# SyncE branches over the general path before it waits for the stores of the output

### What does this kernel compute?

```python
def reference(x, w1, w2, b2, sparse_mask, qweight, lut4, lut8, bias):
    attn = einsum('ds,td->st', w1, w2) * sparse_mask
    x = layernorm(x + gelu(einsum('bds,st->bdt', x, attn) + b2))
    mask = norm(x) > 64.0
    y_l = einsum('bsi,oi->bso', x, dequant_kbit(qweight, lut4, 4))
    y_h = einsum('bsi,oi->bso', x, dequant_kbit(qweight, lut8, 8))
    return layernorm(x + where(mask, y_h, y_l) + bias)
```

### What does the change do?

On SyncE the waits for the stores move into a function, `all_stored`. It is called at the start of the general path, which loads and stores the same buffers again, and once more behind the `If`, where the way past the general path arrives. The flag is read, and the branch taken, before these waits. No other engine's program is changed.

```diff
@@ -354,10 +354,13 @@
                 sp.dma_start(out[LAST * P:, half], rows[:, LAST % 4, half]).then_inc(last_stored, 16)
             sp.wait_ge(flag_made, 1)
             wanted = nc.sync.value_load(flag[0:1, 0:1], min_val=0, max_val=1)
-            for s in range(4):
-                sp.wait_ge(stored[s], 16 * (TILES // 4 - (s == LAST % 4)))
-            sp.wait_ge(last_stored, 32)
+            def all_stored():
+                for s in range(4):
+                    sp.wait_ge(stored[s], 16 * (TILES // 4 - (s == LAST % 4)))
+                sp.wait_ge(last_stored, 32)
+
             with nc.sync.If(wanted > 0):
+                all_stored()
                 for b in range(KB):
...
                 sp.wait_ge(sems["stored"], 32 * TILES + 16)
+            all_stored()
```

### What did one profiled run look like?

The page is one execution under the profiler, slowest core; times in us unless marked ns, Lnnn a source line. Parts: engine busy times, 40 slices in busy tenths (PEclk is TensorE's granted clock), DMA queues, the critical chain, the costliest instruction groups (busy, mean ns, idle before and its releaser), DMA issues.

```text
span 318.1 us, 5053 instructions
## 1 busy us (share of the span) xinstructions
PE 297.5 (94%) x1907; PEld 259.5 (82%) x1907; DVE 195.4 (61%) x349; ACT 183.2 (58%) x244; POOL 116.0 (36%) x179
## 2 busy tenths in 40 slices
PE   7699879999999999999999999999999999999960
PEld 3587666676677899999999999999998888888860
DVE  1668899868483899799788666502044354352461
ACT  1576856878778779877798959322134453313110
POOL 3000000424334498899889930000033333323220
PEclk9899997999999999999999999999999999999995
DMA  7999945599999910101011111116427875442222
GB/s 228 380 373 383 353 162 208 161 255 258 207 206 181 189 38 33 35 16 52 16 52 34 52 34 52 51 40 171 172 69 246 278 255 192 184 181 102 114 116 77
DMA packets 27344, 49.36 MB, mean 155 GB/s; under 512 B 2352, under 2 KB 11824, under 8 KB 27312
## 3 DMA queue, kind: packets, MB, share of 16 engines
q1 hardware_dynamic: 22960, 40.56, 36.8%
q0 software_dynamic: 4352, 8.39, 14.6%
HBM read 36.36 MB, written 12.58 MB: 154 GB/s over the span
## 4 chain that ended last, share of the span: by engine, by line
PE 67%; DVE 14%; ACT 9%; issue 5%; DMA 2%; POOL 1%; SPq 0%; POOLq 0%; DVEq 0%; ACTq 0%
PE acc L528 16%; PE acc L526 16%; PE acc L527 16%; PE acc L462 4%; ACT leaf L684 3%; DVE dest L943 3%; PE acc L509 3%; PE acc L442 3%; DVE leaf L943 2%; PE acc L443 2%; PE acc L444 2%; ACT zz L727 2%; PE acc L472 2%; DMA q_low<-in_qbits 2%; PE acc L449 1%
## 5 line engine op out<-in xcount | busy, mean ns | idle before, releaser
L526 PE MATMUL acc<-lin,zz 128*128 128x256 f32 (+2 forms) x424 | 130.1, 307 | 0.0
L528 PE MATMUL acc<-lin,zz 128*128 128x256 f32 (+2 forms) x424 | 129.7, 306 | 0.0
L527 PE MATMUL acc<-lin,zz 128*128 128x256 f32 (+2 forms) x424 | 129.6, 306 | 0.0
L527 PEld LDWEIGHTS acc<-lin,zz 128*128 128x128 f32 x424 | 80.2, 189 | 4.0
L528 PEld LDWEIGHTS acc<-lin,zz 128*128 128x128 f32 x424 | 80.1, 189 | 4.1
L526 PEld LDWEIGHTS acc<-lin,zz 128*128 128x128 f32 x424 | 80.0, 189 | 4.1
L684 ACT ACTIVATE leaf<-planes,lut,flip 128x1024 f32<-128x1024 uint8 x56 | 67.3, 1233 | 0.0
L943 DVE COPY_PREDICATED leaf<-planes,leaf 128x1024 f32<-128x1024 uint8 x32 | 43.2, 1350 | 13.6 <-ACT leaf L684 12.9
L1323 POOL DMA_DIRECT2D z<-in_xr x16 | 19.6, 1228 | 81.4 <-ACT z L666 74.1
L785 ACT ACTIVATE junk<-rows,cols 128x1024 bf16<-128x1024 f32 x15 | 17.2, 1149 | 39.2 <-POOL cols L1297 39.2
L426 PE MATMUL acc<-w,w 128*128 128x272 f32 (+1 forms) x128 | 32.5, 415 | 4.5 <-DMA w<-in_w1b 3.2
(11 more groups left out here) (105 smaller groups left out, 443.9 us busy)
## 6 DMA issues: line engine op xcount, KB each, us to landing
z<-in_xt SPq DMA_DIRECT2D x16, 512.0 KB, 11.1
z<-in_xr POOLq DMA_DIRECT2D x16, 512.0 KB, 8.4
out_rows<-rows SPq DMA_DIRECT2D x15, 512.0 KB, 3.1
out_rows<-parts SPq DMA_DIRECT2D x32, 128.0 KB, 1.9
rows<-out_rows SPq DMA_DIRECT2D x16, 256.0 KB, 2.6
w<-in_w1b SPq DMA_DIRECT2D x7, 512.0 KB, 10.0
off_band<-in_mask_rest SPq DMA_DIRECT2D x8, 448.0 KB, 4.5
w<-in_w2b SPq DMA_DIRECT2D x3, 1024.0 KB, 11.3
```

The source lines that it names most:

```text
L526: nc.tensor.matmul(bank, hi, w_hi, start=k == 0, stop=False)
L527: nc.tensor.matmul(bank, hi, w_lo, start=False, stop=False)
L528: last = nc.tensor.matmul(bank, lo, w_hi, start=False, stop=k == KB - 1)
```

### How fast was the old version?

| what | value |
| --- | --- |
| time, median of 3 | 319.81 us (319.77 to 320.41) |
| the profiled execution's own time | 319.89 us |
| its span | 318.1 us |
| TensorE busy | 297.5 us (94%) |
| VectorE busy | 195.4 us (61%) |
| ScalarE busy | 183.2 us (58%) |
| GpSimd busy | 116.0 us (36%) |

### What was predicted before the run?

SyncE's chain behind the last arithmetic was taken to bound the end: branch at 312.65, about 3.6 us to a drain at 316.2, end at 316.5. That is 1.6 us less, 319.8 - 1.6 = 318.2 us, range 317.7 to 319.1.

### Faster or slower?

The kernel needs nearly the same time, 0.42% less.

The changed kernel takes 319.08 us (318.07 to 320.46, 22 runs) against 320.56 us (319.72 to 320.96, 22 runs) of the kernel before in the same comparison. The ratio is 0.9958, with a 95% interval of 0.9948 to 0.9968: 0.42% faster, or 1.35 us of 320.56; the two medians are 1.48 us apart. The three times of before that were known first (319.77, 319.81 and 320.41) had two from the low end of its 22, and its profiled execution, at 319.89 us, is from there too.

A forecast was written before the change was run, and what follows sets the result against it.

The forecast's parts named there:

- Main cause: At SyncE's end: its branch's 2.75 us, exposed behind the last stores' landing, would run beside the 2.35 us wait for them.
- The rival: At SyncE's branch: what it waits for comes only when the stores are done, 319.9 us; chance of within 0.2% 0.11.
- Size: Whole kernel: 1.6 us less, from 319.8 to 318.2 us, by an earlier end of the program.
- The branch starts at 312.65: On SyncE, once the check of the flag's value is done, the branch can start at about 312.65 us.
- The branch's way takes 3.6 us while stores move: SyncE from branch to drain: about 3.6 us, between 2.75 us undisturbed and VectorE's 4.4 us, so a drain at 316.2.
- 0.3 us behind it: From SyncE's drain to the program's end, where the engines meet: 0.3 us, drain at 316.2 and end at 316.5.
- The base: Time of the kernel before, from which the gain was taken off: 319.8 us.
- The floor: VectorE's drain at 315.9 keeps the program from ending before about 316.2, 1.9 us earlier than before.

### Why was the prediction right about the overlap and wrong about its size?

The prediction said that SyncE's branch past the general path costs 2.75 us, that this time stood exposed behind the landing of the last stores, and that taken first it would run beside their landing, so the kernel would be faster by 1.6 us (318.2 us from 319.8).

**Main cause, right.** The gain is the overlap of SyncE's branch with the landing of the last two stores. Before, the branch started only when they had landed; now it starts while they move. The changed kernel took 0.9958 of the time before (0.9948 to 0.9968). With the wait for those two stores alone put back ahead of the branch it took 1.001 of it (1.0001 to 1.0018), and SyncE's branch stood again right behind the landing, at 315.6, with its next jump at 318.3. So neither the placement of the code nor the waits for the fifteen earlier tiles have a part that shows. The rival, that the branch's target arrives only when the stores are done and nothing is gained, is refuted by the same pair of times.

**Size, missed.** The measured gain is 1.35 us (0.42% of 320.56 us; the medians are 1.48 us apart). That it comes near the forecast 1.6 us is in part luck. Three terms of the sum were wrong, and they partly cancel:

- *The branch starts at 312.65.* This is the step of the sum that failed. It started at 313.94 in the profiled execution. The prediction took the issue of the second store at the 351 ns of the kernel before; it took 1631 ns, 1.28 us more. (Two smaller parts cancel: VectorE's aggregation of the last tile's statistics, ahead of these stores, started 0.18 us later, and the load of the flag took 0.17 us less.) The cause is TensorE, which branches over its own general path at the same time: that branch brings a 16 KB fetch of instructions. In all five traces in which this fetch started 0.04 to 0.09 us before SyncE's issue, the issue lasted until about 0.3 us behind the end of the fetch. In the two in which it started behind the issue, the kernel before among them, the issue took 0.35 and 0.40 us. With TensorE's branch left out the issue took 351 ns and the kernel 0.9922 of the time before (0.9906 to 0.9939); with GpSimd's left out it still took 1253 ns. These two intervals of the ratio, of the changed kernel and of the one without TensorE's branch, lie apart, so the branch costs time in more than the one traced execution. How the fetch holds up the issue is not shown, nor how often the stall comes.
- *The branch's way takes 3.6 us while stores move.* It took 2.6 us, from the branch at 313.94 to the first wait at 316.52. The prediction drew the 4.4 us of VectorE and the 4.0 us of TensorE into it as a price of contention. With SyncE as the only engine that branches, the way took 2.5 us, and with TensorE's or GpSimd's beside it 2.6 and 2.8 us. One engine's way does not price another's, and the trace of the kernel before already had a row against contention: GpSimd branched at 310.4 and drained at 313.1, 2.7 us, of which the last 1.5 us lay beside moving stores. One execution, with the flag read ahead of the stores, did show 3.9 us on SyncE; why is open.
- *0.3 us behind it.* From the first wait to the end of the span 0.56 us passed (316.52 to 317.08), since waits that had been satisfied ahead of the branch, and a jump, now stand behind it.

The rows of GpSimd in the kernel before, its branch and its drain:

```profile
L1349 POOLq COMPARE_BRANCH  x1: 45/45/45, 310.4 to 310.4; - x1
...
L83 POOLq DRAIN  x1: 1452/1452/1452, 313.1 to 313.1; - x1
```

Together: 312.65 + 3.6 + 0.3 = 316.55, rounded to 316.5, was forecast as the end of the span, and 313.94 + 2.58 + 0.56 = 317.08 was measured. Of the difference 0.18 us lies ahead of SyncE's chain, since VectorE's aggregation started at 309.11 and not at 308.93.

**The base, too low.** The forecast was taken off 319.8 us. The kernel before has a median of 320.56 us over 22 runs. This is the larger part of the miss in the time itself: of the 0.88 us between the forecast 318.2 and the median after, 319.08 us, 0.75 us is the base. The median lies at the very end of the forecast range (317.7 to 319.1), and the ratio times the base, 319.21 us, just outside it; from the true base the forecast of 1.6 us would have been 318.96 us. What the 0.75 us consists of no trace shows, as the profiled execution of the kernel before, 319.89 us, was a short one too. A gain of 1 us needs a base that is known better than by three times that spread over 0.64 us.

**The floor, right.** The prediction named VectorE's drain (its last instruction before the engines meet) plus 0.3 us as what SyncE can't beat. In the changed kernel it wasn't reached: VectorE drained at 315.7 and SyncE at 316.9. With TensorE's branch left out it was: SyncE drained at 315.9, VectorE at 316.3, and the span ended at 316.6. With SyncE's branch left out the kernel took 0.9915 of the time before (0.9903 to 0.9928), and the landing of the stores (316.2) and VectorE's drain (316.3) stood together.

That a taken branch is paid with a fetch of instructions is also what the Trainium skill says, in "Runtime: NRT & Kernel Launch", section "Instruction fetch mechanics": a branch to a target outside the engine's buffered pages has to wait for a DMA of the target page. The traces agree: two of the 17 packets on the queue that carries 16 KB pieces of instructions go with TensorE's branch, and with SyncE as the only engine that branches an 8 KB packet on the other instruction queue started 0.94 us behind its branch and took 0.47 us, while SyncE's next instruction started 2.5 us behind it. Whether ScalarE's short way in the kernel before, 0.46 us from its branch to its drain, is short because its target was buffered is not shown by a run here.

### What carries over to other kernels?

A branch over a path that is never taken still has a price, 2.5 to 2.8 us on SyncE here; take it while the engine waits for its last stores anyway, and put the waits on both ways behind it. Price such a move by the chain issue, load, branch, arrival of that engine itself, name the next floor (the slowest drain of the others, the landing), and allow for a step of the size seen here, 1.3 us, that comes from another engine's fetch. For gains near 1 us compare the last stretch from a common mark (here the start of VectorE's aggregation of the last tile's statistics) to the end, and take the base from many runs.

### What did the runs show of the hardware?

- A store's issue on SyncE can be held up by TensorE's instruction fetch: 1.25 to 1.63 us in place of 0.33 to 0.40, until about 0.3 us behind the end of the 16 KB packet. That packet took 0.99 to 1.41 us. Whether the order of the two differs more often in the changed kernel than in the one before is open: in both kernels with the wait for the last stores ahead of SyncE's branch the fetch came later (1.5 and 1.6 us behind TensorE's branch in place of 1.0), but these are two executions.
- The stores landed sooner when fewer engines branched: 2.1 to 2.2 us behind their issue with SyncE's branch alone or with SyncE's and GpSimd's, and for the slower of the two 3.3 to 4.4 us in the other eight traces. Which branch makes the difference is open.
- The way from branch to next instruction differed by engine with the same kind of code: 2.5 to 2.8 us on SyncE in all traces in which it branches but one (3.9 us), and in the kernel before 2.7 us on GpSimd and 4.5 us on VectorE.
